# A mixture of experts: gathers of expert outputs replaced by adds into a token table in DRAM

**Profile.** How to read it: one execution, slowest core, us unless ns; L and a number is a source line. 1 busy time by engine, 2 the same in 40 slices (tenths; PEclk the granted TensorE clock), 3 DMA queues, 4 the chain that set the end, 5 groups by cost and what they waited for, 6 DMA issues and landing times. The chain is left out here.

```text
span 2955.6 us, 50034 instructions
## 1 busy us (share of the span) xinstructions
PE 2391.2 (81%) x15468; PEld 1790.7 (61%) x15468; DVE 1681.2 (57%) x3724; ACT 1245.4 (42%) x3020; POOL 1277.8 (43%) x1450
## 2 busy tenths in 40 slices
PE   4799997776699994399999999998898589999300
PEld 2333333454699994266666666665676489999300
DVE  4678885886344442466666666654467534444233
ACT  1377774121355552156555555665111145545100
POOL 0000000456455553445454544432154645555576
PEclk8799998897799997699999999999999789999655
DMA  3123331122455552111111111101333255555243
GB/s 92 41 94 113 110 103 68 77 89 82 155 191 171 177 187 100 44 37 48 37 52 37 41 44 36 34 23 56 113 128 114 81 171 188 173 174 171 90 121 108
DMA packets 177783, 293.36 MB, mean 99 GB/s; under 512 B 18588, under 2 KB 119903, under 8 KB 177624
## 3 DMA queue, kind: packets, MB, share of 16 engines
q1 hardware_dynamic: 136120, 161.54, 16.8%
q0 software_dynamic: 41504, 129.86, 12.9%
HBM read 153.60 MB, written 117.44 MB: 92 GB/s over the span
## 5 line engine op out<-in xcount | busy, mean ns | idle before, releaser
L1480 POOL TENSOR_SCALAR hb_pr<-hb_pr,hb_rec 128x128 f32<-128x128 f32 (+3 forms) x512 | 263.7, 535 | 378.1 <-DVE hb_rec L1707 377.2
L1636 ACT ACTIVATE hb_pr<-hb_p_s,hb_nmax 128x128 f32<-128x128 f32 (+3 forms) x512 | 265.5, 526 | 243.1 <-DVE hb_nmax L1703 243.1
L1703 DVE TENSOR_REDUCE hb_nmax<-hb_p_s 128x2 f32<-128x256 f32 (+3 forms) x256 | 203.2, 818 | 7.8 <-PE hb_p_s L1555 2.7
L1568 PE MATMUL hb_p_t<-k_ident,hb_pr 128*128 128x128 f32 x1280 | 180.4, 280 | 27.6 <-POOL hb_pr L1480 15.4
L748 DVE TENSOR_REDUCE ha_nmax<-ha_p_s 128x1 f32<-128x512 f32 x256 | 174.9, 690 | 46.5 <-PE ha_p_s L610 40.2
L1568 PEld LDWEIGHTS hb_p_t<-k_ident,hb_pr 128*128 128x128 f32 x1280 | 142.8, 142 | 68.8 <-issue 30.9
L686 ACT ACTIVATE ha_pt<-ha_p_t 128x512 f32<-128x512 f32 x256 | 146.5, 598 | 84.5 <-PE ha_p_t L626 82.5
L555 POOL DMA_DIRECT2D expert_in<-ha_zeros x32 | 28.1, 877 | 332.5 <-ACT ha_pt L686 321.8
L936 POOL DMA_INDIRECT expert_in<-mb_h,mb_index x128 | 126.6, 989 | 81.2 <-DVE mb_index L861 42.7
L936 POOL DMA_INDIRECT expert_in<-ma_h,ma_index x128 | 126.1, 985 | 79.4 <-DVE ma_index L861 40.8
L1489 POOL DMA_INDIRECT hb_rows<-expert_out,hb_index x128 | 131.6, 1028 | 63.9 <-issue 44.9
(11 more groups left out here) (382 smaller groups left out, 6810.5 us busy)
## 6 DMA issues: line engine op xcount, KB each, us to landing
ea_w<-in_L_ffn_w SPq DMA_DIRECT2D x96, 256.0 KB
eb_w<-in_L_ffn_w SPq DMA_DIRECT2D x96, 256.0 KB
expert_in<-ha_zeros POOLq DMA_DIRECT2D x32, 640.0 KB
ea_xin<-expert_in SPq DMA_DIRECT2D x32, 640.0 KB
expert_out<-ea_y POOLq DMA_DIRECT2D x32, 640.0 KB, 4.1
eb_xin<-expert_in SPq DMA_DIRECT2D x32, 640.0 KB
expert_out<-eb_y POOLq DMA_DIRECT2D x32, 640.0 KB, 4.1
heads_b_out<-hb_o SPq DMA_DIRECT2D x64, 256.0 KB, 2.0
```

What stands on the lines that cost most here:

```text
L1480: ins = eng.tensor_scalar(pr[x.p % 2][:, h, part], pr[x.p % 2][:, h, part], rec[:, t, h:h + 1], 1.0, ALU.mult, ALU.mult)
L1568: ins = eng.transpose(p_t[:, h, at * P:(at + 1) * P], pr[x.p % 2][:, h, OFF[t] + s * P:OFF[t] + (s + 1) * P], C.ident[:])
L1636: ins = eng.activation(pr[x.p % 2][:, h, part], p_s[t % 2][:, h, 0:(t + 1) * P], ACT.Exp, bias=nmax[:, t, h:h + 1], accum_out=sums[:, t, h ...
L1703: eng.tensor_reduce(nmax[:, t, :], p_s[t % 2][:, :, 0:(t + 1) * P], AX, ALU.max, negate=True).then_inc(max_done, 1)
```

**Old kernel.**

| | before |
|---|---|
| time, median of three | 2966.24 us |
| profiled execution / its span | 2957.4 us / 2955.6 us |
| TensorE busy in the span | 2391.2 us (81%) |
| VectorE busy | 1681.2 us (57%) |
| ScalarE busy | 1245.4 us (42%) |
| GpSimd busy | 1277.8 us (43%) |
| DMA, mean over the span | 99 GB/s, 293.36 MB |
| mean granted TensorE clock | 0.903 |

**Task.**

```python
w, idx = _gate(xf, wg)                      # softmax, 4 of 8 groups, top 4 experts, weights normed
pos = (jnp.cumsum(oh, axis=0) * oh).sum(-1) - 1
keep = pos < cap
dest = jnp.where(keep, fe * cap + pos, E * cap)
buf_tok = jnp.full((E * cap + 1,), N, jnp.int32).at[dest].set(tok)[:-1]
buf_w = jnp.zeros((E * cap + 1,), x.dtype).at[dest].set(w.reshape(-1))[:-1]
xe = xp[buf_tok].reshape(E, cap, DIM)
h = jax.nn.silu(jnp.einsum('ecd,edh->ech', xe, w1)) * jnp.einsum('ecd,edh->ech', xe, w3)
out = jnp.einsum('ech,ehd->ecd', h, w2) * buf_w.reshape(E, cap, 1)
y = jnp.zeros((N + 1, DIM), x.dtype).at[buf_tok].add(out.reshape(E * cap, DIM))[:N]
z = jax.nn.silu(xf @ sw1) * (xf @ sw3) @ sw2
return (y + z).reshape(shape)
```

**Modification.** Rows of `expert_in` grow from 256 to 289 elements: after the normed row stand the 32 gate weights of the token and its number. Slots without a token hold weight 0 and the number of a spare row; a table of such rows is stored for all experts during the attention stages. `mix` also stores x into a table `token_rows` in DRAM. `experts` takes the gate weight and the number out of its rows, ScalarE multiplies the output by the weight as it leaves PSUM, and GpSimd issues five indirect DMAs per expert that add the rows into `token_rows`; the adds of one expert start when those of the expert before have ended. The rounding and splitting of w1 and w3 moves from GpSimd to ScalarE and VectorE. `heads_b` loads x back from `token_rows` with plain DMAs and its first head enters after 8 slots, not 12. At the end `token_rows` is copied to the output, by two queues. The gathers, `expert_out` and `collect` go.

```diff
 CHUNK = CAP // 2
+ROW = D + E + 1
 PICKS = TOPK * QT
 HT = QT // 2
-HPICKS = TOPK * HT
-MIX_CHAIN = 50
+MIX_CHAIN = 52
...
+def blank_rows(eng, blank, ready):
+
+    eng.memset(blank[:], 0.0).then_inc(ready, 1)
+    eng.wait_ge(ready, 1)
+    eng.iota(blank[:, :, ROW - 1].bitcast(U32), pattern=[[P, CT]], base=TOKENS, channel_multiplier=1).then_inc(ready, 1)
+    eng.wait_ge(ready, 2)
...
+    chain.did(eng.tensor_copy(M.weight[:], M.score[:]))
...
-    chain.did(eng.tensor_tensor(by_half(C.weight[:, b, :]), M.best[:].rearrange("p k (h t) -> p k h t", t=HT),
-                                M.rec[:].rearrange("p (h t) -> p h t", t=HT).unsqueeze(1).to_broadcast([P, TOPK, 2, HT]), ALU.mult))
+    eng.wait_ge(M.picked_ready, b + 1)
+    chain.step(eng.tensor_tensor(M.weight[:], M.weight[:], M.picked[u][:], ALU.mult))
+    chain.did(eng.tensor_tensor(M.h2[u][:, :, D:D + E], M.weight[:], bc(M.rec[:], E), ALU.mult))
+    chain.did(eng.tensor_copy(M.h2[u][:, :, ROW - 1].bitcast(U32), C.token[:, b, :]))
...
-    chain.step(eng.tensor_scalar(by_half(C.slot[:, b, :]), M.dest[:].rearrange("p (k h t) -> p k h t", k=TOPK, t=HT),
-                                 float(SLOTS), None, ALU.min))
...
+                if x := item(2):
+                    wait_apart(eng, C, z_done, (x.n + 1) * 2)
+                    eng.dma_start(T["xs"][0:TOKENS, :].rearrange("(b t p) d -> b p t d", t=QT, p=P)[x.n], C.x[:, x.n, :, :]).then_inc(x_stored, 16)
...
+                    e, i, used = turn * R + u, u % 2, turn * (R // 2) + u // 2
+                    wait_apart(eng, C, x_psum[i], used)
+                    wait_apart(eng, C, meta_done[i], used * 2)
+                    eng.dma_start(xin[i][:], T["xe"].rearrange("(e i p) d -> e p i d", i=CT, p=P)[e]).then_inc(rows_loaded[i], 16)
...
+            def weights_high(x):
+                eng.wait_ge(rows_loaded[x.p % 2], (uses(x) + 1) * 48)
+                wait(eng, up_psum, x.n * NU - NU)
+                wait(eng, w13_split[1 - x.p % 2], uses(x) + (x.p % 2))
+                eng.activation(w13s[x.p % 2][0][:], w13[x.p % 2][:], ACT.Copy).then_inc(w13_high, 1)
...
-                    wait(eng, stored[x.p], x.turn * 16)
-                eng.activation(y[x.p][:, tiles[0]:tiles[-1] + 1, :].rearrange("p i d -> p (i d)"),
-                               p_y[:, 0:len(tiles) * D], ACT.Copy).then_inc(y_ready, 1)
+                    wait(eng, stored[x.p % 2], uses(x) * (CT * 16))
+                for j, i in enumerate(tiles):
+                    ins = eng.activation(y[x.p % 2][:, i, :], p_y[:, j * D:(j + 1) * D], ACT.Copy, scale=weight[x.p][:, i:i + 1])
...
+                if item(0):
+                    weights_high(item(0))
...
+            def placed(x):
+                eng.wait_ge(rows_loaded[x.p % 2], (uses(x) + 1) * 48)
+                wait(eng, stored[x.p % 2], (uses(x) - 1) * (CT * 16))
+                eng.tensor_copy(token[x.p][:], xin[x.p % 2][:, :, ROW - 1].bitcast(U32)).then_inc(meta_done[x.p % 2], 1)
+                eng.tensor_copy(weight[x.p][:], xin[x.p % 2][:, :, D + x.n]).then_inc(meta_done[x.p % 2], 1)
+
+            def weights_low(x):
+                eng.wait_ge(w13_high, x.n + 1)
+                eng.tensor_tensor(w13s[x.p % 2][1][:], w13[x.p % 2][:], w13s[x.p % 2][0][:].bitcast(F32),
+                                  ALU.subtract).then_inc(w13_split[x.p % 2], 1)
...
-                    eng.dma_start(T["ye"][0:SLOTS, :].rearrange("(e i p) d -> e p i d", i=CT, p=P)[x.n], y[x.p][:]).then_inc(stored[x.p], 16)
-                if x := item(0):
-                    split(x, w13[x.p], w13s[x.p], rows_loaded[x.p], (x.turn + 1) * 48, up_psum, x.n * NU - NU, w13_high, w13_split[x.p])
+                    wait_apart(eng, C, stored[1 - x.p % 2], (uses(x) + x.p % 2) * (CT * 16))
+                    for i in range(CT):
+                        eng.indirect_dma_start(T["xs"], bass.IndirectOffsetOnAxis(ap=token[x.p][:, i:i + 1], axis=0),
+                                               y[x.p % 2][:, i, :], None, bounds_check=TOKENS + CAP - 1, oob_is_err=True,
+                                               compute_op=ALU.add).then_inc(stored[x.p % 2], 16)
                 if x := item(1):
-                    split(x, w2[x.p], w2s[x.p], w2_loaded[x.p], (x.turn + 1) * 16, y_psum, x.n * NG - NG, w2_high, w2_split[x.p])
...
-def collect(nc, C, T):
...
+def store(nc, C, T):
+
...
+        src = T["xs"][0:TOKENS, :].rearrange("(b r) d -> b r d", b=B)
+        out = T["out"]
...
-            with eng.Fori(0, B) as b:
-                eng.wait_ge(added, (b + 1) * PICKS)
-                eng.dma_start(T["out"].rearrange("b (t p) d -> b p t d", p=P)[b], C.x[:, b, :, :]).then_inc(stored, 16)
-            eng.wait_ge(stored, B * 16)
+            for b in range(0, B, 2):
+                eng.dma_start(out[b], src[b]).then_inc(rows_stored, 16)
+            eng.wait_ge(rows_stored, B // 2 * 16)
+
+        @block.scalar
+        def _(eng):
+            for b in range(1, B, 2):
+                eng.dma_start(out[b], src[b]).then_inc(others_stored, 16)
+            eng.wait_ge(others_stored, B // 2 * 16)
...
-    HEAD = 12
+    HEAD = 8
...
+            def load(unit):
+                rows = T["xs"][0:TOKENS, :].rearrange("(u t p) d -> u p t d", t=HT, p=P)[unit]
+                eng.dma_start(C.x[:].rearrange("p b (h t) d -> p (b h) t d", t=HT)[:, unit, :, :], rows).then_inc(x_loaded, 16)
+
+            load(0)
             for i, name in enumerate(("w_q", "w_k", "w_v")):
                 eng.dma_start(stage[i].rearrange("p (k n) -> p k n", k=DK),
                               T[name].rearrange("(k p) h d -> p k (h d)", p=P)).then_inc(w_loaded[i], 16)
+            with eng.Fori(1, B * 2) as unit:
+                wait_apart(eng, C, x_loaded, unit * 16)
+                load(unit)
+            eng.wait_ge(x_loaded, B * 2 * 16)
...
-            def gather(y, part):
-                if part == 0:
-                    wait_apart(eng, C, index_ready, unit(y) + 1)
-                    wait_apart(eng, C, added, unit(y) * HPICKS)
-                for c in range(part * HPICKS // 2, (part + 1) * HPICKS // 2):
-                    eng.indirect_dma_start(rows[:, c, :], None, T["ye"], bass.IndirectOffsetOnAxis(ap=index[:, c:c + 1], axis=0),
-                                           bounds_check=SLOTS, oob_is_err=False).then_inc(gathered, 16)
+            def refill(x):
+                e = x.turn * (R // 2) + x.p // 2
+                eng.dma_start(T["xe"].rearrange("(e i p) d -> e p i d", i=CT, p=P)[e], blank[:]).then_inc(blank_stored, 16)
...
+                if (x := head(1)) and x.p % 2 == 0:
+                    refill(x)
...
-    T["xe"] = nc.dram_tensor("expert_in", (SLOTS, D), F32, kind="Internal").ap()
-    T["ye"] = nc.dram_tensor("expert_out", (SLOTS + 1, D), F32, kind="Internal").ap()
+    T["xe"] = nc.dram_tensor("expert_in", (SLOTS, ROW), F32, kind="Internal").ap()
+    T["xs"] = nc.dram_tensor("token_rows", (TOKENS + CAP, D), F32, kind="Internal").ap()
```

More of the change, by code:

```diff
@@ L875, in mix @@
         oT = [sp.sb(f"oT{i}", [P, KO, S]) for i in range(R)]
-        h2 = [sp.sb(f"h2_{i}", [P, QT, D]) for i in range(R)]
+        M.h2 = h2 = [sp.sb(f"h2_{i}", [P, QT, ROW]) for i in range(R)]
+        M.weight = sp.sb("weight", [P, QT, E])
         h2t = sp.sb("h2t", [P, DK, S])
@@ L912, in _, with slot @@
                 eng.dma_start(wo_rows[:], T["w_o"].rearrange("(k p) h d -> p k (h d)", p=P)).then_inc(wo_loaded, 16)
[L913 to L916, removed]
+            def slot(u, item):
+                if y := item(0):
+                    wait_apart(eng, C, y_psum[y.p], y.turn)
                     if attention == "a":
-                        src = L.ut[:, b, :, :]
+                        src = L.ut[:, y.n, :, :]
                     else:
-                        src = T["ot"].rearrange("(b g) p q -> b p g q", g=PAIRS)[b]
-                    eng.dma_start(oT[u][:], src).then_inc(oT_loaded[u], 16)
+                        src = T["ot"].rearrange("(b g) p q -> b p g q", g=PAIRS)[y.n]
+                    eng.dma_start(oT[y.p][:], src).then_inc(oT_loaded[y.p], 16)
+                if x := item(2):
+                    wait_apart(eng, C, z_done, (x.n + 1) * 2)
+                    eng.dma_start(T["xs"][0:TOKENS, :].rearrange("(b t p) d -> b p t d", t=QT, p=P)[x.n], C.x[:, x.n, :, :]).then_inc(x_stored, 16)
+            pipeline(eng, B, R, 2, slot)
             for u in range(R):
                 eng.wait_ge(oT_loaded[u], B // R * 16)
-            if attention == "b":
-                eng.wait_ge(wo_loaded, 16)
+            eng.wait_ge(x_stored, B * 16)
         @block.gpsimd
@@ L1082, in experts @@
 def experts(nc, C, T, tag):
-    R = 2
+    R = 4
     with ExitStack() as stack:
         sp = Space(nc, stack, "e" + tag)
[L1092 to L1099, removed]
+        xin = [sp.sb(f"xin{i}", [P, CT, ROW]) for i in range(2)]
+        token = [sp.sb(f"token{i}", [P, CT], U32) for i in range(R)]
```

(132 more changed lines are left out.)

60 lines of the change are left out of this document (30 added, 30 removed).

**After the run.** Change in run time: -4.6%.

The changed kernel takes 2828.7 us (median of four runs, 2825.33 to 2829.98); the kernel before took 2965.21 us in the same comparison (2960.83 to 2969.77). The ratio is 0.9538, 95% interval 0.9521 to 0.9555: 136.5 us, or 4.6%, less. The forecast was 2813 us with a range of 2755 to 2880.

What follows compares the result with a forecast made beforehand. TensorE was taken as the limit in the expert stages, idling around them. From 2966 us: 150 off (end), 45 off (attention b), plus 7 (last adds), 10 (mixes) and 25 (expert slots) gave 2813 us, range 2755 to 2880.

Steps and rivals of the forecast that it cites:

- The end: After the last matmuls: about 190 us of gathers replaced by an estimated 40 us, saving 150 us.
- The new tail: End of kernel: last expert's five adds, a barrier and a 4.2 MB DRAM-to-DRAM copy (24 us), estimated 40 us together.
- The start of attention b: From 1180 to 1240 us, first heads wait for gathers and sums; plain loads and heads from slot 8 save 45 us.
- The part on the last adds: End of stage a: the last expert's adds give back 7 us.
- Both mixes: Both mixes: more VectorE steps and wider rows give back 10 us.
- The expert slots: Expert stages: ScalarE's rounding and five-piece output leave TensorE idle 0.4 us per expert, 25 us for 64.
- The cause that was named: Expert slots: ScalarE rounds w1 and w3, about 1.1 us, ahead of output the next down product waits for.
- That an expert's adds fit into the slot: Expert stages: the chain of an expert's adds fits into the 11.7 us of a slot.
- the road to a slower kernel that the prediction named: Expert stages: adds' chain of 15.5 us per expert loses some 240 us, time about 3050 us; slower given 0.06.

**Why the prediction was nearly right, and where it was off.**

The main cause of the outcome is the end of the kernel. Before, GpSimd issued 128 gathers after the last matmul while all else waited, and 192.6 us passed from the last product to the end of the span; after, it was 37.8 us. In the kernel before, with those gathers and their sums left out and nothing else touched, the time fell by 170.4 us, to 2793.9 us. The changed kernel gained 136.5 us because other parts gave some of this back.

The forecast gain was 153 us. Its main step, the end, was right; that the sum came within 16 us is in part luck. In the two traces the expert stages cost 34 us more than forecast and attention b's start saved 11 us less, while the mixes cost 14 us less than forecast and the end saved 5 us more.

- **The end, forecast 150 us saved: right, 154.8 us.** The new tail was put at 40 us and took 37.8. Two errors cancelled in it. The copy of 4.2 MB from DRAM to DRAM was priced at 24 us by the pace of the expert stage and took 17.5. The last adds with their landing and the barrier, some 16 us in the forecast, took 20.3 us.
- **The start of attention b, forecast 45 us saved less 7 us for the last adds, 38 in all: 27.2 us.** The part on loads was near: from the start of the stage to the first scores it took 86.6 us before (1155.2 to 1241.8) and 46.0 us after (1200.2 to 1246.2), 40.6 us less. The part on the last adds was too small: from the last product to the start of the next stage it took 6.7 us before and 20.1 us after, 13.4 us more instead of 7. The last expert's adds waited for those of the one before, and each issue takes 1.56 us, not a gather's 1.02.
- **Both mixes, forecast 10 us longer: not seen.** The stretch from the first scores of attention b to the second expert stage became 6.7 us shorter, the one up to the first expert stage 2.5 us longer. These stretches hold the heads too, so the mixes' own part is not separated; a cost of 10 us doesn't show. Nor did relieving GpSimd and VectorE of gathers and sums help the heads much, where TensorE is busy for 192 us of 200: from first scores to last output product about 815 us before and 813 us after.
- **The expert slots, forecast 0.4 us of TensorE idle each and 25 us in all: the mechanism was right, the size was the miss. The two stages took 59 us more.** The slot went from 11.7 to 12.4 and then 12.5 us. The cause that was named, ScalarE's rounding of w1 and w3 ahead of the output copies, shows as 0.75 us of idle weight loading per slot and 0.48 us of idle matmul. With rows written instead of added, so that this cause stood nearly alone, the slot was 12.3 to 12.4 us, 0.7 us over before, and the two stages took 41 us more than before. So the term was short even for the one cause that it priced, and a second limit stood behind it. Some microseconds lie outside the steady slots: at the end of each stage the last down product waited 4.4 to 4.7 us for GpSimd's split of w2, which comes after the adds of an earlier expert, where it had waited 2.0 us before.
- **That an expert's adds fit into the slot was taken for granted, and this step failed, though by little.** It was not argued from an add, as the kernel before had none; with a gather's price it holds. An issue of adds took 1.63 us against 0.99 for writing the same rows, and the fifth landed 3.8 us after its issue began. When ScalarE's output copies were put ahead of the rounding the time fell by just 6.4 us, and the slot was 12.5 to 12.6 us with no matmul and no ScalarE on the chain of waits: 7.7 us of add issues, 3.8 us to land and 0.9 us to the next add. With rows written instead of added it fell by 31.6 us, mostly at the stage ends, and the slot stayed near 12.4 us. With both, it fell by 69.2 us, the slot was 11.7 us again, and the two expert stages were within 4.4 us of their old length. So the road to a slower kernel that the prediction named, a chain of adds longer than the slot, was real; it came to about 12.5 us, not to the 15.5 that would have undone the gain.

**What to carry to other kernels.**

Look first at what runs after the last matmul: 128 gathers that are cheap beside other work cost their full length there, and combining the rows inside stages that TensorE fills took 155 us off the end, though the new expert stages cost 59 us. When one limit of a pipelined slot is removed and little happens, ask for a second one just behind; here only removing both showed it, and the two alone summed to 38 us against 69 for the pair. In an engine's program order, try the copy that empties a PSUM bank ahead of preparation for a later item: here that took 6.4 us off while the adds stood behind it, and 37.7 us once they were replaced by writes.

**What the runs showed of the hardware.**

- An indirect DMA that adds 128 rows of 1 KB to DRAM is shown with 1.63 us on GpSimd, the same DMA writing them with 0.99 us. With adds waiting for adds, the fifth of an expert landed 3.8 us after its issue began.
- By the counts, added rows went one to a packet, written rows four: 14,369 against 4,849 packets for 13.1 and 13.2 MB, and 38.4% against 14.2% of the DMA engines' time. The share of all DMA in the expert stage was 0.8 against 0.54 at about the same 175 GB/s, so GB/s alone would not have shown it.
- The DRAM-to-DRAM copy of whole 512 KB blocks on two queues moved 4.19 MB within 17.5 us, in 128 packets of some 33 KB and 112 small ones. That is 240 GB/s, against 177 in the expert stage before; the store of the same bytes from SBUF, in the kernel without the last gathers, ran at 295 GB/s.
